# A gated edge pass re-staged: one-hot two superblocks ahead, spreading one ahead, four sums in a row, bins read by one load

## The chip, the core and the metric

The kernel runs on one core of one Trainium2 chip. The metric is device time in microseconds (us) of one execution; lower is better. The kernel before takes 12857.25 us, the median of three runs (12851.33 to 12857.71).

## What is computed

Four graph networks run one after the other on 6250 nodes with 128 features and 100000 edges sorted by their destination: a relational and attention network of three layers (L0), a gated convolution (L1), an attention network with edge scores (L2), and two transformer convolutions (L3). The change reaches all edge passes, and rewrites that of L1:

```python
h = jax.nn.relu(_ln(x @ W1 + b1, g1, bt1))
row, col = (edge_index[0], edge_index[1])
h_src = h[row]
ef = jnp.concatenate([h_src, h[col]], axis=1)
edge_weights = jax.nn.sigmoid(jax.nn.relu(ef @ We1 + be1) @ We2 + be2)[:, 0]
aggr = jax.ops.segment_sum(edge_weights[:, None] * h_src, col, num_segments=n)
```

For L3 there is `rel_t = last_update[src] - t`, `cos(rel_t * Wt + bt)` beside 64 message features of each edge; the kernel makes these edge features in the pass of L1 and stores them.

## The kernel before

Nodes lie in 49 bins of 128, one node of a bin on each partition. Edges are padded per bin to groups of 256 (`GT` = 2 tiles of 128 edges); four groups make a superblock of 8 tiles and 1024 slots, and there are `NSUPER` = 110 superblocks. The last superblocks hold filler slots alone. A pass over the edges walks the superblocks. Seven passes do so: three of L0 and one of L2 (`attention_edges`), one of L1 (`gated_edges`), two of L3 (`conv_edges`).

In each pass GpSimd (`gather_rows`) gathers, tile by tile, one row per edge from a table in HBM into a ring of `RING` = 4 row buffers; it goes on with a superblock four later once the sums of the old one are made. The other engines have programs of their own, written out in order, that meet in semaphores alone. `hold` is a wait for an older use of a buffer, `park` a NOP that keeps a wait by itself.

`gated_edges`, one lap for superblock n, with o = n-1:

- DVE: `find_rel` of n (L1963), multiply the rows of o by their gates (L1969), read four bin numbers, add the destination part to the rows of n (L1975), first sum into its bin (L1955), relu and weights (L1981), reduce to the dot (L1984), second sum, one-hot of n+1 (L948), two operations on the angle (L1991, L1993), third and fourth sum.
- TensorE (PE): read four bin numbers, spread the destination rows of n with the flipped one-hot (L1832, 16 matmuls), sum groups 0 and 1 of o (L1868, 8 matmuls), turn `rel` (L1843), transpose the features of o (L1859, 8), make the angle (L1849, 2 matmuls of 512 columns), transpose the one-hot of n+1 (L1823, 8), sum groups 2 and 3.
- ScalarE (ACT): copy of the turned `rel` (L1909), copy of the turned features (L1914), sigmoid (L1918), copy of the flipped one-hot of n+1 (L1901), sine (L1925). Sigmoid and sine each bring a table load with them.
- SyncE (SP): stores one-hot, flipped one-hot and features for the passes of L3 (512 KB each), and loads messages (256 KB).

A bin number is read with `load_bin` (L938): one register load from SBUF, a fused register operation and an assertion of its bounds. It is used as an address on the engine that has read it. In `conv_edges` DVE reads numbers 0 and 1 before the first sum (L1676) and 2 and 3 between the second half of the convolution and the scans; PE reads two and two likewise. In `attention_edges` PE reads four, DVE two and two. ACT reads one per lap.

PSUM: in the gated pass bank 0 takes the flipped one-hot, bank 1 the spread rows and, after them, `rel` and the angle, bank 2 the turned features, and bank 3 two sums at a time.

Of the kernel before, what the change touches and what calls it, by code (L numbers as in the profile page):

```python
# [20 lines left out]
ALU = mybir.AluOpType  # L21
# [888 lines left out]
def superblock_pairs(engine, step):  # L910

    step((0, 0), None)
    for s in range(RING):
        step(after((0, s)), (0, s))
    full = (NSUPER - 1) // RING
    for q in range(1, full):
        for s in range(RING):
            step(after((q, s)), (q, s))
    for s in range(NSUPER - 1 - RING * full):
        step(after((full, s)), (full, s), s < NSUPER - 2 - RING * full)  # L920
    step(None, (full, NSUPER - 1 - RING * full))


# [17 lines left out]
def load_bins(engine, g, u):  # L941
    return [load_bin(engine, g, u, k) for k in range(GPS)]
# [41 lines left out]
def attention_edges(g, name, table, index, scored_edges=False, conv=None):  # L984
# [7 lines left out]
    with Pass(g, name) as p:  # L992
# [53 lines left out]
        with nc.Block() as block:  # L1046
# [130 lines left out]
            def _(act):  # L1177
# [17 lines left out]
                def step(n, m, o):  # L1195
# [22 lines left out]
                    if m:  # L1218
                        scale_sums(m, load_bin(act, g, number(m), 0))
# [5 lines left out]
            def _(v):  # L1225
# [90 lines left out]
                def step(n, m, o):  # L1316
# [64 lines left out]
def conv_edges(g, name, conv):  # L1381
# [4 lines left out]
    with Pass(g, name) as p:  # L1386
# [46 lines left out]
        with nc.Block() as block:  # L1433
# [39 lines left out]
            def _(pe):  # L1473
# [67 lines left out]
                def step(p, n, m, o):  # L1541
# [5 lines left out]
                    if p:  # L1547
                        bins = [load_bin(pe, g, number(p), k) for k in range(2)]
                    if m:
                        turn_line(m)  # L1550
                    if p:
                        spread_half(p, 0, bins)
                        bins += [load_bin(pe, g, number(p), k) for k in range(2, GPS)]
# [12 lines left out]
            def _(act):  # L1566
# [10 lines left out]
                def step(p, n, m):  # L1577
# [15 lines left out]
                    scale_sums(m, load_bin(act, g, u, 0))  # L1593
# [3 lines left out]
            def _(v):  # L1597
# [80 lines left out]
                def step(p, n, m, o):  # L1678
# [4 lines left out]
                    if o:  # L1683
                        bins = [load_bin(v, g, number(o), k) for k in range(2)]
                        add_sums(o, 0, bins)
                        add_sums(o, 1, bins)
# [4 lines left out]
                    if o:  # L1691
                        bins += [load_bin(v, g, number(o), k) for k in range(2, GPS)]
# [20 lines left out]
def gated_edges(g):  # L1713
# [4 lines left out]
    with Pass(g, "edges1") as p:  # L1718
# [7 lines left out]
        flippedT = p.buffer("onehotT", (P, ST, P))  # L1726
# [13 lines left out]
        flip_out = p.semaphore("flip_out")  # L1740
        (ring_kept, onehot_made, onehot_flipped, flipped_kept, dst_spread, dst_taken, dot_made, gate_made, rows_weighted,
         sums_made, sums_taken, chain, loaded, rel_made, rel_flipped, relT_kept, angle_ready, angle_made, cos_made,
         feat_flipped, featT_kept) = (
# [3 lines left out]
                 "relT_kept", "angle_ready", "angle_made", "cos_made", "feat_flipped", "featT_kept"))  # L1747
        flip_b, dst_b, feat_b, sum_b = g.bank[0], g.bank[1], g.bank[2], [g.bank[3][:, 0:D], g.bank[3][:, 512:512 + D]]

        angle_b, relT_b = dst_b[:, 0:ST * 64], dst_b[0:ST + 1, 512:512 + P]  # L1750
        rec = g.rec.rearrange("(t p) r -> p t r", p=P)
        with nc.Block() as block:
# [6 lines left out]
            def _(sp):  # L1759
# [5 lines left out]
                def load(q, s):  # L1765
                    u = q * RING + s
                    hold(sp, feat_flipped, u - 1)
                    park(sp)
                    sp.dma_start(feat[s % 2][:, :, 64:128], rec[:, bass.ds(u * ST, ST), 0:64]
                                 ).then_inc(message_in[s % 2], 16)  # L1770

                def store_onehot(q, s):
                    u = q * RING + s
                    sp.wait_ge(flipped_kept, u + 1)
                    park(sp)
                    sp.dma_start(g.onehot_d[:, bass.ds(u * (ST * P), ST * P)],
                                 onehot[s][:, :, :].rearrange("p t c -> p (t c)")).then_inc(onehot_out[s], 16)
                    sp.dma_start(g.flip_d[:, bass.ds(u * (ST * P), ST * P)],
                                 flippedT[:, :, :].rearrange("p t c -> p (t c)")).then_inc(flip_out, 16)

                def store(q, s):
                    u = q * RING + s
                    sp.wait_ge(featT_kept, u + 1)
                    park(sp)
                    sp.dma_start(g.edge_feat[:, bass.ds(u * (ST * P), ST * P)], featT[:, s % 2, :]
                                 ).then_inc(feat_out[s % 2], 16)

                def turn(now, one_on, two_on):

                    if one_on:  # L1790
                        store_onehot(*one_on)
                    if two_on:
                        load(*two_on)
                    store(*now)

                def further(q, s, n):
                    return (q + (s + n) // RING, (s + n) % RING)
                load(0, 0)
                load(0, 1)
                store_onehot(0, 0)  # L1800
                full = (NSUPER - 2) // RING
                for s in range(RING):
                    turn((0, s), further(0, s, 1), further(0, s, 2))
                for q in range(1, full):
                    for s in range(RING):
                        turn((q, s), further(q, s, 1), further(q, s, 2))
                for s in range(NSUPER - full * RING):
                    left = NSUPER - full * RING - s
                    turn((full, s), further(full, s, 1) if left > 1 else None, further(full, s, 2) if left > 2 else None)
                for s in range(2):  # L1810
                    sp.wait_ge(feat_out[s], 16 * NSUPER // 2)
                for s in range(RING):
                    sp.wait_ge(onehot_out[s], 16 * -(-(NSUPER - s) // RING))
                sp.wait_ge(flip_out, 16 * NSUPER)

            @block.tensor
            def _(pe):
                def flip_onehot(n):
                    u = number(n)
                    pe.wait_ge(onehot_made, u + 1)  # L1820
                    hold(pe, flipped_kept, u)
                    for j in range(ST):
                        ins = pe.transpose(flip_b[:, j * P:(j + 1) * P], onehot[n[1]][:, j, :], g.ident[:, :])  # L1823
                    ins.then_inc(onehot_flipped, 1)

                def spread(n, bins):

                    u = number(n)
                    pe.wait_ge(flipped_kept, u + 1)
                    hold(pe, angle_made, u)  # L1830
                    for j in range(ST):
                        ins = pe.matmul(dst_b[:, j * P:(j + 1) * P], flippedT[:, j, :],  # L1832
# [4 lines left out]
                def turn_rel(n):  # L1837

                    u = number(n)
                    pe.wait_ge(rel_made, u + 1)  # L1840
                    pe.wait_ge(dst_taken, u + 1)
# [3 lines left out]
                def make_angle(n):  # L1845

                    pe.wait_ge(relT_kept, number(n) + 1)
# [4 lines left out]
                def flip_features(o):  # L1852

                    u, s = number(o), o[1] % 2
                    pe.wait_ge(cos_made, u + 1)
                    pe.wait_ge(message_in[s], 16 * (o[0] * (RING // 2) + o[1] // 2 + 1))
                    hold(pe, featT_kept, u)
# [826 lines left out]
```

## Time and profile before

| what | us |
|---|---|
| median of three runs | 12857.25 |
| span of the profiled execution | 12856.3 |
| gated pass, first to last dot (L1984) | 6682.1 to 8112.7 |
| PE busy, whole span | 8431.6 (66%) |
| DVE busy | 9131.8 (71%) |
| GpSimd busy | 6799.3 (53%) |
| ACT busy | 3454.2 (27%) |

Busy times are of one profiled execution; register and semaphore instructions are not counted as busy. PEclk, where it stands, is the share of TensorE's full clock that was granted. The three attention passes of L0 lie at about 1900 to 6300 us, the gated pass at 6670 to 8120, the attention pass of L2 at 8400 to 9900, and the two convolution passes at 9966 to 11290 and 11450 to 12750.

### The profile page before, as it was taken

How to read it: one execution, taken by the hardware profiler on the slowest of the kernel's cores; microseconds unless marked ns; L12 is line 12 of the kernel's file. 1: busy time of each engine (PE TensorE's matmuls, PEld its weight loads, DVE VectorE, ACT ScalarE, POOL GpSimd, SP SyncE). 2: the span in 40 equal slices, each digit the busy share in tenths (PEclk: the TensorE clock that was granted, in tenths of full speed). 3: DMA queues.
4: the chain of work that ended last, by engine and by line, in shares of the span. 5: the costliest groups of instructions: out<-in, count | busy, mean ns of one | idle time of the engine just before them, and what ended most of it. 6: DMA issues, size and time to landing. Idle time of an engine off the chain costs nothing. (4 is left out here: it accounts for less than half of the span.)

```text
span 12856.3 us, 187332 instructions
## 1 busy us (share of the span) xinstructions
PE 8431.6 (66%) x50988; PEld 6809.1 (53%) x50988; DVE 9131.8 (71%) x15379; ACT 3454.2 (27%) x7929; POOL 6799.3 (53%) x7047
## 2 busy tenths in 40 slices
PE   3555077776778767787547777357762777767774
PEld 3444035655356543565446665245552777657774
DVE  8665548895488964898656666568876777757776
ACT  0111033332333323333214444223331111111111
POOL 2777007772077730777316666047760666536663
PEclk8555588887888878888767777656665888778886
DMA  4333674443744438444327777212241777847775
GB/s 185 108 108 98 160 319 107 108 107 39 321 112 107 108 59 327 107 108 108 58 78 225 226 225 216 46 49 56 56 48 48 225 231 228 205 136 231 230 228 128
DMA packets 825851, 1885.66 MB, mean 147 GB/s; under 512 B 378601, under 2 KB 437430, under 8 KB 785512
## 3 DMA queue, kind: packets, MB, share of 16 engines
q0 software_dynamic: 306624, 795.04, 26.4%
q1 hardware_dynamic: 518312, 1079.56, 23.9%
q8 instruction: 435, 7.13, 0.2%
q14 instruction: 480, 3.93, 0.1%
HBM read 1284.84 MB, written 589.18 MB: 146 GB/s over the span
## 5 line engine op out<-in xcount | busy, mean ns | idle before, releaser
L972 POOL DMA_INDIRECT h<-table,edges_ring x3984 | 3771.7, 947 | 1538.8 <-issue 1172.6
L1147 PE MATMUL bank<-h,edges_onehot 128*128 128x260 f32 (+1 forms) x5312 | 1550.6, 451 | 426.4 <-issue 296.6
L972 POOL DMA_INDIRECT edges_rows<-table,edges_ring x1512 | 1455.2, 962 | 570.9 <-issue 440.0
L1147 PEld LDWEIGHTS bank<-h,edges_onehot 128*128 128x128 f32 x5312 | 1153.9, 249 | 737.7 <-issue 341.9
L2436 POOL DMA_INDIRECT rec<-dst,slots x782 | 842.2, 1077 | 432.8 <-issue 414.2
L1258 DVE TENSOR_TENSOR_SCAN bank<-edges_fresh,edges_top,bank 4x1024 f32<-4x1024 bf16 x440 | 1026.6, 2333 | 3.3 <-PE bank L1122 3.3
L1265 DVE TENSOR_TENSOR_SCAN edges_top<-edges_fresh,bank 4x1024 f32<-4x1024 bf16 x440 | 995.7, 2263 | 0.5 <-issue 0.2
L1122 PE MATMUL bank<-ident,edges_score 128*4 128x128 f32 x3520 | 652.0, 348 | 491.3 <-DVE edges_score L1298 490.2
L972 POOL DMA_INDIRECT acc<-table,edges_ring x664 | 706.0, 1063 | 364.1 <-issue 184.4
L961 POOL COPY edges_ring<-rel_idx 128x64 uint32<-128x64 uint32 (+1 forms) x42 | 10.2, 244 | 1613.3 <-POOLq L154 1613.1
L1487 PE MATMUL bank<-edges_w_e,edge_score 128*128 128x128 f32 x3520 | 842.1, 329 | 0.0
L1191 ACT ACTIVATE edges_narrow_onehot<-edges_onehot 128x1024 bf16<-128x1024 f32 x444 | 469.1, 1057 | 1092.3 <-DVE edges_onehot L948 1090.1
L961 POOL COPY edges_ring<-src_idx 128x64 uint32<-128x64 uint32 (+1 forms) x56 | 13.3, 237 | 1384.9 <-POOLq L154 1324.2
L1314 DVE TENSOR_TENSOR acc<-acc,bank 128x260 f32 (+1 forms) x1760 | 663.4, 377 | 67.9 <-PE bank L1147 15.3
L1487 PEld LDWEIGHTS bank<-edges_w_e,edge_score 128*128 128x128 f32 x3520 | 698.3, 246 | 0.0
L1122 PEld LDWEIGHTS bank<-ident,edges_score 128*4 128x4 f32 x3520 | 322.3, 101 | 676.4 <-DVE edges_score L1298 524.2
L1582 ACT ACTIVATE edges_drop<-bank 128x4 f32<-128x4 f32 x220 | 38.2, 174 | 2204.3 <-PE bank L1525 2204.3
L358 PE MATMUL bank<-source_w_rel,source_curT 128*128 128x512 f32 x1176 | 549.0, 612 | 89.7 <-DVE x L424 32.9
L1147 PE MATMUL bank<-edges_rows,edges_onehot 128*128 128x260 f32 (+1 forms) x1728 | 521.4, 462 | 114.1 <-issue 82.6
L1203 ACT ACTIVATE edges_onehotT<-bank 128x1024 bf16<-128x1024 bf16 x440 | 450.6, 1024 | 519.8 <-PE bank L1082 512.7
L1676 DVE TENSOR_TENSOR acc<-acc,bank 128x132 f32 x880 | 256.0, 291 | 409.8 <-PE bank L1537 330.1
L948 DVE TENSOR_TENSOR edges_onehot<-bank,places 128x1024 f32<-128x1024 f32 x444 | 540.6, 1218 | 0.1
(416 smaller groups left out, 19792.0 us busy)
## 6 DMA issues: line engine op xcount, KB each, us to landing
table<-x SPq DMA_DIRECT2D x154, 1040.0 KB, 8.0
edge_score<-edge_feat SPq DMA_DIRECT2D x220, 512.0 KB, 4.2
edges_onehot<-onehot_d SPq DMA_DIRECT2D x220, 512.0 KB, 3.7
table<-h SPq DMA_DIRECT2D x77, 1040.0 KB, 8.0
table<-source_typed_rows SPq DMA_DIRECT2D x63, 1040.0 KB, 8.1
h<-table,edges_ring POOLq DMA_INDIRECT x3984
onehot_d<-edges_onehot SPq DMA_DIRECT2D x110, 512.0 KB, 3.0
flip_d<-edges_onehotT SPq DMA_DIRECT2D x110, 512.0 KB
```

What stands on the lines that cost most here:

```text
L358: ins = pe.matmul(g.bank[2 + half][:, q * 512:(q + 1) * 512], curT[:, j, :], w_rel[:, r:r + 4, :].rearrange("p r c -> p (r c)"), start=Tru ...
L948: v.tensor_tensor(onehot[:, :, :], place1.unsqueeze(1).to_broadcast([P, ST, P]), g.places[:, tiles_of(u)].unsqueeze(2).to_broadcast([P, ST ...
L972: pool.indirect_dma_start(out=rows[s % R][:, j, :], out_offset=None, in_=table, in_offset=bass.IndirectOffsetOnAxis(ap=ring[:, s * ST + j: ...
L1122: ins = pe.transpose(score_b[0:HEADS, j * P:(j + 1) * P], score[s][:, j, :], g.ident[:, :])
L1147: ins = pe.matmul(sum_b[k % 3], onehot[s][:, j, :], rows[s][:, j, A0:W], start=j == k * GT, stop=j == (k + 1) * GT - 1)
L1191: act.activation(narrow[:, :, :].rearrange("p t c -> p (t c)"), onehot[n[1]][:, :, :].rearrange("p t c -> p (t c)"), ACT.Copy).then_inc(na ...
L1203: act.activation(flippedT[s][:, :, :].rearrange("p t c -> p (t c)"), narrow_b[:, :] if conv is None else flip_b[:, :], ACT.Copy).then_inc( ...
L1258: v.tensor_tensor_scan(score_b[0:HEADS, :], fresh[s][:, 0:SLOTS_SB], score_b[0:HEADS, :], top[1 - s][:, SLOTS_SB - 1:SLOTS_SB], ALU.add, A ...
L1265: v.tensor_tensor_scan(top[s][:, ::-1], fresh[s][:, SLOTS_SB:0:-1], score_b[0:HEADS, ::-1], -BIG, ALU.add, ALU.max).then_inc(top_made, 1)
L1314: v.tensor_tensor(part, part, sum_b[k % 3], ALU.add).then_inc(sums_taken, 1)
L1487: ins = pe.matmul(e_b[half][:, j * P:(j + 1) * P], feat[s][:, tile * P:(tile + 1) * P], w_e[:, :], start=True, stop=True)
L2436: pool.indirect_dma_start(out=rec, out_offset=bass.IndirectOffsetOnAxis(ap=slots[s][0:n, j:j + 1], axis=0), in_=recs[s][0:n, j * REC:(j + ...
```

## The change

- `load_bin` is gone. `load_bins` reads a run of bin numbers with one register-load instruction for all of them, without the register operation and the assertion. All passes use it: DVE and PE read the four numbers of a superblock at once; in the convolution passes this is ahead of the first sum on DVE and ahead of `turn_line` on PE.
- In the gated pass every engine walks `turns_of`: in a turn, o = n-1, f = n+1 and b = n+2. The one-hot is made, flipped, copied and stored for b; the spreading is done for f, a turn before its use.
- PE order of a turn: turn `rel` of n, transpose features of o, angle of n, read bins of f, four sums of o, spread f, flip the one-hot of b.
- DVE order: rel of n, weigh rows of o, read bins of o, add destination part of n, sum 0, relu and weights, sum 1, reduce, one-hot of b, first angle operation, sum 2, second angle operation, sum 3. Sums 0 and 1 wait for group 1, sums 2 and 3 for group 3.
- ACT order is as before, with the copy for b in the place of that for n+1.
- The flipped one-hot has two buffers. The angle and `rel` have bank 2; the turned features share bank 0 with the flipped one-hot; the four sums have four places in bank 3.

```diff
-def load_bin(engine, g, u, k):
-    return engine.value_load(g.bin_row[0:1, bass.ds(u * GPS + k, 1)], min_val=0, max_val=NBINS - 1)
+def load_bins(engine, g, u, first=0, count=GPS):
+    at = g.bin_row[0:1, u * GPS + first:u * GPS + first + count]
+    _, bins = g.nc.values_load_multi_w_load_instructions(
+        at, engines=(engine.engine,), min_val=0, max_val=NBINS - 1, skip_runtime_bounds_check_because=...)
+    return list(bins)
 # conv_edges, DVE
                     if o:
-                        bins = [load_bin(v, g, number(o), k) for k in range(2)]
+                        bins = load_bins(v, g, number(o))
                         add_sums(o, 0, bins)
...
-                    if o:
-                        bins += [load_bin(v, g, number(o), k) for k in range(2, GPS)]
                     if m:
                         scan_both(m)
 # gated_edges
+        def turns_of(engine, step):
+            for i in range(-2, NSUPER + 1):
+                step(*[u if 0 <= u < NSUPER else None for u in (i - 1, i, i + 1, i + 2)])
 # PE
                 def flip_features(o):
+                    pe.wait_ge(cos_made, o + 1)
+                    pe.wait_ge(message_in[o % 2], 16 * (o // 2 + 1))
+                    hold(pe, featT_kept, o)
+                    pe.wait_ge(flipped_kept, min(o + 3, NSUPER))
...
+                def step(o, n, f, b):
+                    if n is not None:
                         turn_rel(n)
+                    if o is not None:
                         flip_features(o)
+                    if n is not None:
                         make_angle(n)
+                    if f is not None:
+                        bins = load_bins(pe, g, f)
+                    if o is not None:
+                        for k in range(GPS):
+                            sum_group(o, k)
+                    if f is not None:
+                        spread(f, bins)
+                    if b is not None:
+                        flip_onehot(b)
 # DVE
                 def take(o, k, bins):
+                    v.wait_ge(sums_made, GPS * o + k // 2 * 2 + 2)
...
+                def step(o, n, f, b):
...
+                    if n is not None:
+                        add_dst(n)
+                    if o is not None:
                         take(o, 0, bins)
+                    if n is not None:
+                        weigh_ends(n)
+                    if o is not None:
                         take(o, 1, bins)
+                    if n is not None:
+                        sum_ends(n)
+                    if b is not None:
+                        onehot_ahead(b)
+                    if n is not None:
+                        find_turns(n)
```

## Rows read from the trace of the kernel before

**Rows 1.** Stretches of the span: us, each engine's busy time, granted clock, DMA share, GB/s.
```profile
6780.00:7980.00 1200.00, 878.77 (x4751) 734.78 (x4751) 762.88 (x1119) 541.93 (x653) 794.19 (x756) 0.76 0.72 225
7980.00:8140.00 160.00, 89.07 (x486) 74.61 (x486) 75.20 (x113) 54.65 (x67) 60.76 (x57) 0.73 0.77 154
9966.00:11180.00 1214.00, 938.96 (x6583) 861.58 (x6583) 917.29 (x2162) 205.38 (x923) 781.39 (x835) 0.82 0.73 226
```

**Rows 2.** Groups of instructions on GpSimd: an attention stretch (2000 to 2800), the gated stretch.
```profile
L972 POOL DMA_INDIRECT h<-table,edges_ring x474 | 448.7, 947 | 149.2 <-issue 140.5 <-POOL edges_ring L961 7.8 <-PE bank L1147 0.9
...
L972 POOL DMA_INDIRECT acc<-table,edges_ring x560 | 595.5, 1063 | 297.4 <-issue 155.7 <-PE bank L1868 133.1 <-POOL edges_ring L961 8.6
```

**Rows 3.** Line L1975, 6780 to 7980: one of its two row buffers; DVE's idle time before both.
```profile
L1975 DVE TENSOR_TENSOR acc<-acc,bank x70: 1220/1222/1223, 6784.1 to 7969.9; 128x1024 f32<-128x1024 f32 x70
...
  issue: 212.7, 88
```

**Rows 4.** Timeline of the gated pass: start, us, engine, line; in brackets idle before, releaser.
```profile
7301.04 2.02 PE L1849 MATMUL bank<-edges_angle_w,edges_relT 9*128 9x512 f32 x2
...
7311.74 1.22 DVE L1975 TENSOR_TENSOR acc<-acc,bank 128x1024 f32<-128x1024 f32 x1 [2.63 <-issue]
7312.88 0.28 DVE L1955 TENSOR_TENSOR acc<-acc,bank 128x128 f32 x1
...
7316.93 1.97 PE L1823 MATMUL bank<-ident,edges_onehot 128*128 128x128 f32 x8 [1.22 <-DVE edges_onehot L948]
...
7318.69 1.91 PE L1868 MATMUL bank<-acc,edges_onehot 128*128 128x128 f32 x8
7318.94 1.02 ACT L1901 ACTIVATE edges_onehotT<-bank 128x1024 f32<-128x1024 f32 x1 [2.01 <-PE bank L1823]
...
7319.98 1.28 ACT L1925 ACT_TABLE_LOAD   x1
...
7320.75 2.44 PE L1832 MATMUL bank<-dst,edges_onehotT 128*128 x16
...
7321.04 1.22 DVE L1969 TENSOR_TENSOR acc<-acc,edges_gate 128x1024 f32<-128x1024 f32 x1
7321.28 0.63 ACT L1925 ACTIVATE edges_feat<-edge_score 128x512 f32<-128x512 f32 x1
...
7323.03 1.06 PE L1868 MATMUL bank<-acc,edges_onehot 128*128 128x128 f32 x8
...
7326.40 1.06 PE L1859 MATMUL bank<-ident,edges_feat 128*128 128x128 f32 x8
...
7327.40 1.12 PE L1849 MATMUL bank<-edges_angle_w,edges_relT 9*128 9x512 f32 x2
```

**Rows 5.** Line L938 (register loads): min/median/max ns; two rows of the gated stretch, two of a convolution.
```profile
L938 DVEq TENSOR_LOAD <-bin_row x373: 296/578/1178, 6780.4 to 7979.1; - x187
...
L938 PEldq TENSOR_LOAD <-bin_row x372: 293/299/1337, 6789.3 to 7977.6; - x186
...
L938 DVEq TENSOR_LOAD <-bin_row x374: 297/301/332, 10002.5 to 11097.6; - x187
...
L938 DVEq FUSED_REGOPS  x374: 190/190/190, 10002.9 to 11098.0; - x187
```

**Rows 6.** Timeline of the first convolution pass, sums and what adds them.
```profile
10603.51 1.17 PE L1537 MATMUL bank<-h,edges_onehot 128*128 128x132 f32 x8
...
10605.08 0.29 DVE L1676 TENSOR_TENSOR acc<-acc,bank 128x132 f32 x1 [0.33 <-PE bank L1537]
...
10606.27 0.19 PE L1513 MATMUL bank<-ones,edges_linked 1*32 1x1 f32 x2 [1.58 <-DVE edges_linked L1618]
...
10620.16 1.97 PE L1537 MATMUL bank<-edges_rows,edges_onehot 128*128 128x132 f32 x8
...
10622.29 0.29 DVE L1676 TENSOR_TENSOR acc<-acc,bank 128x132 f32 x1 [2.07 <-PE bank L1537]
```

More of the change, by code:

```diff
@@ L907, in superblocks @@
     step(None, None, (end, 1))
[L910 to L921, printed above, removed]
 def number(qs):
@@ L933, in tiles_of @@
     return bass.ds(u * ST, ST)
-def load_bin(engine, g, u, k):
-    return engine.value_load(g.bin_row[0:1, bass.ds(u * GPS + k, 1)], min_val=0, max_val=NBINS - 1)
-def load_bins(engine, g, u):
-    return [load_bin(engine, g, u, k) for k in range(GPS)]
+def load_bins(engine, g, u, first=0, count=GPS):
+    at = g.bin_row[0:1, u * GPS + first:u * GPS + first + count]
+    _, bins = g.nc.values_load_multi_w_load_instructions(
+        at, engines=(engine.engine,), min_val=0, max_val=NBINS - 1,
+        skip_runtime_bounds_check_because="the chip bounds every bin number by the last bin where it is made")
+    return list(bins)
 def make_onehot(v, g, u, onehot, onehot_made, place1=None):
@@ L1547, in step @@
                     if p:
-                        bins = [load_bin(pe, g, number(p), k) for k in range(2)]
+                        bins = load_bins(pe, g, number(p))
                     if m:
@@ L1683, in step @@
                     if o:
-                        bins = [load_bin(v, g, number(o), k) for k in range(2)]
+                        bins = load_bins(v, g, number(o))
                         add_sums(o, 0, bins)
@@ L1725, in gated_edges @@
         onehot = [p.buffer(f"onehot{s}", (P, ST, P)) for s in range(RING)]
-        flippedT = p.buffer("onehotT", (P, ST, P))
+        flippedT = [p.buffer(f"onehotT{s}", (P, ST, P)) for s in range(2)]
         we2, be2 = p.buffer("we2", (P, D)), p.buffer("be2", (P, 1))
@@ L1739, in gated_edges @@
         onehot_out = [p.semaphore(f"onehot_out{s}") for s in range(RING)]
[L1740 removed]
+        flip_out = [p.semaphore(f"flip_out{s}") for s in range(2)]
         (ring_kept, onehot_made, onehot_flipped, flipped_kept, dst_spread, dst_taken, dot_made, gate_made, rows_weighted,
[L1742 to L1743 removed]
+         sums_made, sums_taken, chain, loaded, rel_made, rel_flipped, relT_kept, angle_ready, turns_made, angle_made,
+         cos_made, feat_flipped, featT_kept, weighed) = (
              p.semaphore(n) for n in (
@@ L1783, in store, with store_features @@
+                def store_features(u):
                     sp.wait_ge(featT_kept, u + 1)
                     park(sp)
[L1785 to L1806, printed above, removed]
@@ L1807, in _ @@
-                for s in range(NSUPER - full * RING):
-                    left = NSUPER - full * RING - s
-                    turn((full, s), further(full, s, 1) if left > 1 else None, further(full, s, 2) if left > 2 else None)
+                    sp.dma_start(g.edge_feat[:, u * (ST * P):(u + 1) * (ST * P)], featT[:, u % 2, :]
+                                 ).then_inc(feat_out[u % 2], 16)
+                def step(o, n, f, b):
+                    if o is not None:
+                        store_features(o)
+                    if f is not None:
+                        load_message(f)
+                    if b is not None:
+                        store_onehot(b)
@@ new lines, in find_angle, with step @@
+                def find_angle(n):
+                    v.wait_ge(turns_made, n + 1)
+                    hold(v, cos_made, n)
+                    v.tensor_tensor(angle, angle_b, turns, ALU.subtract).then_inc(angle_made, 1)
+                def step(o, n, f, b):
+                    if n is not None:
+                        find_rel(n)
+                    if o is not None:
+                        weigh(o)
+                        bins = load_bins(v, g, o)
+                    if n is not None:
+                        add_dst(n)
+                    if o is not None:
+                        take(o, 0, bins)
+                    if n is not None:
+                        weigh_ends(n)
+                    if o is not None:
+                        take(o, 1, bins)
+                    if n is not None:
+                        sum_ends(n)
+                    if b is not None:
+                        onehot_ahead(b)
+                    if n is not None:
+                        find_turns(n)
+                    if o is not None:
@@ L1995, in step @@
                         take(o, 2, bins)
+                    if n is not None:
+                        find_angle(n)
+                    if o is not None:
                         take(o, 3, bins)
-                    if n:
-                        c.end(L)
-                ahead((0, 0))
-                superblock_pairs(v, step)
+                turns_of(v, step)
 class Shared:
```

220 lines of the change are left out of this document (89 added, 131 removed).

## The prediction, made before the changed kernel was run

> **What bounds the kernel now.** Read the stretches first, because the seven edge passes have different limits [rows 1]; then, for each kind of pass, what its busiest engine waits for.
>
> The attention passes are bound by GpSimd. 474 gathers take 448.7 us and the idle time before them is 149.2 us, 140.5 of it "issue" and only 0.9 us a wait for PE [rows 2]. One gather costs 597.9/474 = 1.26 us, a superblock 10.1 us, and nothing on another engine shortens that.
>
> In the gated pass GpSimd does wait for PE (133.1 us) [rows 2]; without that wait its gathers cost (595.5 + 155.7 + 8.6)/560 = 1.36 us, 10.9 us per lap, a floor below what it does now. The stretch of 1200 us holds 93 laps (the one-hot and the add at L1975 run once in a lap; 70 of the 93 use the buffer shown) [rows 3], so a lap takes 12.90 us. Before L1975 DVE sits idle for 212.7 us, 2.29 us per lap, and the releaser is "issue" [rows 3]: no semaphore, but the four register loads that stand between L1969 and L1975. One such load on DVE has a median of 0.58 us in this pass against 0.30 us in a convolution, and up to 1.18; PE's reach 1.34 [rows 5]. After this gap comes the serial chain of a lap: add, weights, reduce, one-hot on DVE, its flip on PE (L1823), sums 2 and 3 behind the flip, the last adds, and L1969 of the next lap [rows 4].
>
> The end of that pass, 7980 to 8140, runs at 154 GB/s with the DMA engines busy to 0.77 and GpSimd's count falling [rows 1]: gathers set it, and I leave it unchanged. That leaves about 100 laps, (7980 - 6682)/12.90.
>
> In the convolution passes 835 GpSimd instructions lie in 1214 us [rows 1]; at 8 gathers and an eighth of a copy per lap that is 103 laps of 11.8 us, above the gather floor. There the first sum is added 10605.08, though the matmuls end at 10603.51 + 1.17 = 10604.68, 0.40 us before. Where no load stands just ahead of the add, it follows at 10622.29 after 10620.16 + 1.97 = 10622.13: 0.16 us. So 0.24 us per lap belong to the two loads; and PE waits for what follows this add (1.58 us at L1513) [rows 6], so they lie on the path.
>
> **The change part by part: the bins.** A load now costs a register load, a fused operation of 0.19 us and an assertion. Four in a row become one instruction that fills four registers. The trace has no such instruction. From below it is one read, 0.30 us; from above four reads in series, 1.2 us in a quiet pass [rows 5], 2.3 us where DVE does it in the gated pass [rows 3]. The nearest row is the single load, but four registers are surely no cheaper; I take the middle, 0.75 us, where two loads with their extras now take about 1.0 to 1.2 us. In a convolution lap this gives back 0.2 of the 0.24 us; at 0.30 us all of it, at 1.2 us nothing. Two passes with 103 such laps each: 0.2 x 206 = 41 us, bounds 0 and 49. Four numbers read on PE, and the loss of the second pair ahead of the scans, lie beside running matmuls and vector work: nothing. In the attention passes DVE and PE save as much, beside GpSimd's 10.1 us: nothing.
>
> The Trainium skill ("Runtime: NRT & Kernel Launch", section on instruction fetch mechanics) states about 200 ns per register for a register load, even in bulk; the single loads here, 0.30 us, are no contradiction, and no row has a bulk one. By that figure an estimate for four is 0.8 to 0.9 us, and the convolution term would stay near 41 us.
>
> **The gated pass, what leaves.** The 2.29 us before L1975 go: one load fits under L1969, 1.22 us, which the engine's sequencer runs ahead of, and the spreading is a turn old. The flip of the one-hot no longer stands before sums 2 and 3. DVE's own work, 762.88/93 = 8.2 us [rows 1], is far below a lap. If nothing else waited, a lap would fall to the gather floor.
>
> **What is late next.** In the new order of PE the features of o are transposed first, and they need the sine of o, which ACT makes at the end of the turn before, behind the copy for b, which needs the flip at the very end of PE's turn. Everything that PE does from the feature transposes to the flip is now in one ring, with ACT's tail. On DVE the ring passes through sum 0, since relu, reduce and one-hot are queued behind it. On a full clock, from rows 4:
> - PE: transposes 1.00 (start of L1859 to start of L1849), angle 1.12, sums 0 and 1 1.06, less 0.2 because the sums issue before the angle's last result lands: 2.98.
> - DVE: 0.16 [rows 6] and then sum 0, weights, sum 1, reduce, one-hot: now 7312.88 to 7316.93 = 4.05 with the same work between, 4.21. Beside it PE makes sums 2 and 3 and spreads: 1.06 + about 2.0, hidden.
> - PE: flip of the one-hot 1.06.
> - ACT: copy, table load, sine, from 7318.94 to 7321.28 + 0.63: 2.97, with two waits 3.05.
>
> Sum 11.30 us. At half clock the transposes take 1.76 (start of L1823 to start of L1868), the angle 2.02, the sums 1.91, the flip 1.97; the middle part is then PE's: 8 sums and 16 spreads at 1.76 per eight, 5.28 less 0.2. That is 5.49 + 5.08 + 1.97 + 3.05 = 15.59 us.
>
> The granted clock of the stretch is 0.76 [rows 1], so PE ran 52% of the time at 2.4 GHz and the rest at 1.2. In the lap shown it is at half in L1823 and L1868, after a pause of PE that ended in a wait for the one-hot, and at full again in the L1868 at 7323.03 [rows 4]. With the same share the new lap is 1/(0.52/11.30 + 0.48/15.59) = 13.0 us; with the 0.82 of a convolution [rows 1] (64% full) 12.5. PE's pauses move into one of some 3 us under ACT's tail, its work becomes one block, so I take the middle, 12.8: 0.1 us less per lap, 10 us in 100 laps, bounds +12 and -40. The gap that the loads leave is filled by the ring, which turns with the half clock far more than the old one did.
>
> PE's own load of four stands in that ring, between angle and sums. Its cover is the transposes and the angle, 2.0 us at full clock and 3.6 at half, after some 0.3 us for the waits ahead of it. At 0.75 us it is hidden. The SP queue has the same DMAs in the same turn; messages are asked for more than a turn before use and the flipped one-hot has two buffers, so the added waits on stores are met early: nothing. PE's spread now waits for the add at L1975 of the same turn, which DVE does before sum 0; behind it only the flip is queued, and that needs DVE's later one-hot anyway. Two more turns of filling, one-hots alone: under 10 us and beside the first gathers; I set nothing.
>
> **Sum.** The span is 12856.3 us, 1 us below the median of 12857.25, so I count from the median: -41 in the convolutions, -10 in the gated pass, 0 elsewhere: 12806 us.
>
> **Rivals.**
> - *PE stays at full clock.* Its work, now in one block, keeps the grant near 1; a lap takes 11.3 us, -160 us, with -41: 12656. Against it: 878.77 of 1200 us busy only earn 0.76 now [rows 1], and the pause under ACT is as long as the present ones. 0.12.
> - *PE's load of four is slow (slower than before).* It comes just when one-hot and flipped one-hot are being stored, 1 MB out of SBUF, and in this pass single loads stretch to 1.2 and 1.34 us [rows 5]. Four reads in series at that price are 4.8 to 5.4 us, at the four of DVE 2.3. It decides from 2.0 - 0.3 = 1.7 us on at full clock. At 3.5 us, between these, 1.8 us at full clock and 0.2 at half, some 1.0 on average, show per lap: +100 us, while four serial reads give the convolutions nothing: about 12950. At 2.3 us, +0.3 per lap, it is 12880. 0.20.
> - *No change.* The load of four costs 1.2 us in the convolutions and the gated lap comes out at 12.9: 12857. 0.23.
>
> **How the numbers follow.** The forecast has the remaining 0.45. Measurements of this kernel can tell 0.2%, 26 us. Of the forecast's cases (0 to 49 us in the convolutions, +12 to -40 in the gated pass) some 0.41 are beyond 26 us, 0.04 within. Faster: 0.41 + 0.12 = 0.53. Same: 0.04 + 0.23 = 0.27. Slower: 0.20. The range: below, forecast with both good bounds is 12768, and half of the full-clock case is taken in, to 12710; above, the slow load at 2.3 us and 10 us more, 12890. Outside lie full clock all the way and a load of over 2.3 us, some 0.18.
>
> **What would show it.** Right: no idle "issue" before the add in the gated pass but idle time before sum 0, released by PE; the feature transposes released by ACT's sine; gated laps near 12.8 with the clock near 0.78; the first add in a convolution 0.16 to 0.2 us after its matmuls; attention laps unchanged. Wrong: a granted clock above 0.9 in the gated pass, or idle time of PE between angle and sums released by "issue", as long as the load. What would make the prediction wrong most easily is the clock: a tenth of it is worth some 0.8 us per lap.

## The result, and the profile after

The changed kernel takes 12925.97 us, the median of four runs (12903.39 to 12937.05), against 12854.29 (12849.08 to 12857.71) of the kernel before on the same chip: a ratio of 1.0053, with a 95% interval of 1.0039 to 1.0068. It is slower by half a per cent, and the prediction (12806 us, faster) was wrong in its sign. The profiled execution has a span of 12916.4 us, 60.1 more than before.

First, where these 60 us lie. The lines show, for the two lines that run once in each lap, minimum/median/maximum ns and the first and last start in us: the reduction to the dot in the gated pass (L1944, L1984 of before), and the reduction in the convolutions (L1635, L1651 of before). Each line shown is the larger of two groups of buffers; the starts of the smaller one lie in between.

```profile
L1944 DVE TENSOR_REDUCE edges_dot<-acc x83: 1210/1214/1220, 6678.5 to 8178.4; 128x8 f32<-128x1024 f32 x83
...
L1635 DVE TENSOR_REDUCE edges_score<-h x166: 1182/1183/1221, 10012.9 to 12797.8; 128x32 f32<-128x1024 f32 x166
```

The same lines of before:

```profile
L1984 DVE TENSOR_REDUCE edges_dot<-acc x83: 1219/1220/1221, 6682.1 to 8112.7; 128x8 f32<-128x1024 f32 x83
...
L1651 DVE TENSOR_REDUCE edges_score<-h x166: 1182/1183/1221, 9948.2 to 12737.2; 128x32 f32<-128x1024 f32 x166
```

The gated pass, first dot to last, went from 1430.6 to 1499.8 us: 69 us longer. The two convolutions together went from 2789.0 to 2784.9: 4 us shorter, where 41 were forecast. Even these 4 us are not shown to come from the change: read the same way, the two convolutions take 2778 to 2801 us in the five kernels here that keep single loads in them, and 2785 to 2801 us in the four with one load (conv_filler apart). The rest of the span is 5 us shorter. So there are two questions: what lengthened the gated lap, and what became of the convolution's gain.

**A gated lap of the changed kernel** (timeline: start, us, engine, line; in brackets the idle time before, and its releaser). It answers to [rows 4]; line numbers are the new ones: L1831 transposes the features, L1821 makes the angle, L1840 the four sums, L1796 flips the one-hot, L1892 is the sine, L1914 adds a sum, L934 makes a one-hot.

```profile
7301.31 0.63 ACT L1892 ACTIVATE edges_feat<-edge_score 128x512 f32<-128x512 f32 x1
...
7301.99 1.97 PE L1831 MATMUL bank<-ident,edges_feat 128*128 128x128 f32 x8 [2.12 <-ACT edges_feat L1892]
7303.89 2.07 PE L1821 MATMUL bank<-edges_angle_w,edges_relT 9*128 9x512 f32 x2
...
7305.89 3.39 PE L1840 MATMUL bank<-acc,edges_onehot 128*128 128x128 f32 x16
...
7308.12 0.29 DVE L1914 TENSOR_TENSOR acc<-acc,bank 128x128 f32 x1 [6.39 <-PE bank L1840]
...
7310.78 1.22 DVE L934 TENSOR_TENSOR edges_onehot<-place,places 128x1024 f32<-128x1024 f32 x1
...
7312.05 1.10 PE L1796 MATMUL bank<-ident,edges_onehot 128*128 128x128 f32 x8 [0.98 <-DVE edges_onehot L934]
...
7313.19 1.02 ACT L1870 ACTIVATE edges_onehotT<-bank 128x1024 f32<-128x1024 f32 x1 [1.98 <-PE bank L1796]
...
7315.52 0.63 ACT L1892 ACTIVATE edges_feat<-edge_score 128x512 f32<-128x512 f32 x1
7316.20 1.97 PE L1831 MATMUL bank<-ident,edges_feat 128*128 128x128 f32 x8 [2.12 <-ACT edges_feat L1892]
```

The ring that the prediction named is there, edge by edge: sine, features, angle, sums, the add on DVE that waits 6.39 us for PE, one-hot, flip, copy, sine. One turn is 7315.52 - 7301.31 = 14.21 us. PE waits 2.12 us for the sine, and what follows this wait, transposes, angle and first sums, goes at half clock: 1.90 and 2.00 us from start to start, and 2.23 us from the first sum to the add (7305.89 to 7308.12), where the prediction had 1.00, 1.12 and 1.06 at full. The flip, after PE's longest run of work, takes 1.10 us, at full.

Not every lap is like this one. The sines of the laps behind it start at 7329.89 and 7342.27, so three laps take 14.21, 14.37 and 12.38 us. This pattern of three goes on through the whole stretch from 6800 to 7800 us, and the mean lap in its timeline is 13.66 us. The third of these laps:

```profile
7329.89 0.63 ACT L1892 ACTIVATE edges_feat<-edge_score 128x512 f32<-128x512 f32 x1
...
7330.57 1.09 PE L1831 MATMUL bank<-ident,edges_feat 128*128 128x128 f32 x8 [2.28 <-ACT edges_feat L1892]
...
7331.59 1.12 PE L1821 MATMUL bank<-edges_angle_w,edges_relT 9*128 9x512 f32 x2
...
7332.65 3.66 PE L1840 MATMUL bank<-edges_rows,edges_onehot 128*128 128x128 f32 x16
```

The granted clock in the block of the first lap, in transposes and angle of the third, and in the sums of the third (a stretch, us, busy time of PE, PE's weight loads, DVE, ACT and GpSimd, PEclk, DMA share, GB/s):

```profile
7302.00:7308.10 6.10, 6.10 (x20) 4.26 (x21) 0.00 (x0) 2.40 (x3) 3.50 (x4) 0.50 0.86 290
...
7330.60:7332.60 2.00, 2.00 (x10) 1.12 (x10) 0.00 (x0) 0.97 (x2) 1.43 (x2) 1.00 1.01 387
7332.90:7336.00 3.10, 3.10 (x15) 3.10 (x16) 1.13 (x2) 1.12 (x1) 2.49 (x3) 0.50 0.99 301
```

In the third lap transposes and angle run at full clock, though PE waited for the sine there too (2.28 us), and the clock falls where the sums begin. From the first sum to the first add all laps take at least 2.16 us: the sums are at half clock in every lap, transposes and angle in two of three.

That the block is slow over many laps is seen in the groups of PE (busy us, mean ns, idle time before with its releaser; 6800 to 7800 us, changed kernel):

```profile
L1840 PE MATMUL bank<-acc,edges_onehot 128*128 128x128 f32 x889 | 201.0, 418 | 0.0
...
L1831 PE MATMUL bank<-ident,edges_feat 128*128 128x128 f32 x584 | 122.6, 379 | 158.7 <-ACT edges_feat L1892 158.7
L1796 PE MATMUL bank<-ident,edges_onehot 128*128 128x128 f32 x584 | 78.6, 278 | 41.3 <-DVE edges_onehot L934 41.3
```

The same groups of before, in the same stretch, and the transpose of `rel` (L1843), ahead of which PE's other idle time lies:

```profile
L1823 PE MATMUL bank<-ident,edges_onehot 128*128 128x128 f32 x624 | 153.3, 427 | 103.6 <-DVE edges_onehot L948 103.5
...
L1859 PE MATMUL bank<-ident,edges_feat 128*128 128x128 f32 x616 | 82.9, 278 | 0.0
...
L1843 PE MATMUL bank<-ident,edges_rel 128*9 128x128 f32 x77 | 20.7, 269 | 161.0 <-issue 161.0
```

Flip and feature transposes are of one shape. Before, the flip took 427 ns each, behind PE's wait for the one-hot, and the feature transposes 278; now the flip takes 278, and the feature transposes 379 on average, which is what two laps of three at half clock give. The half clock has moved to the block behind PE's new wait, and all of that block is in the ring. It doesn't come behind every pause: before, PE also sat idle for 2.1 us per lap ahead of L1843, and the feature transposes that come next were at full clock.

What answers to [rows 2, 3] are the groups of GpSimd's gathers and of two adds on DVE, L1933 being L1975 of before:

```profile
L958 POOL DMA_INDIRECT acc<-table,edges_ring x440 | 451.9, 1027 | 287.0 <-PE bank L1840 153.1 <-issue 126.8 <-POOL edges_ring L947 7.0
...
L1914 DVE TENSOR_TENSOR acc<-acc,bank 128x128 f32 x292 | 82.2, 282 | 425.1 <-PE bank L1840 425.1
...
L1933 DVE TENSOR_TENSOR acc<-acc,bank 128x1024 f32<-128x1024 f32 x55 | 66.9, 1217 | 0.0
```

The idle "issue" before the add is gone, as forecast: 0.0. In its place DVE waits 425.1 us in 73 laps, 5.8 us per lap, for PE's sums, and GpSimd waits for them more than before.

### The profile page after: what moved, and what is told of

Same layout as the page of the kernel before. It is cut to its first block and busy times, and to the rows that moved or that the text cites. A ratio compares the mean times of both kernels' runs of the same rounds, so it can differ in the third digit from the quotient of the medians.

```text
span 12916.4 us, 169184 instructions
## 1 busy us (share of the span) xinstructions
PE 8634.2 (67%) x50988; PEld 6934.1 (54%) x50988; DVE 9073.5 (70%) x15379; ACT 3426.6 (27%) x7929; POOL 6756.2 (52%) x7047
## 5 line engine op out<-in xcount | busy, mean ns | idle before, releaser
L1133 PE MATMUL bank<-h,edges_onehot 128*128 128x260 f32 (+1 forms) x5312 | 1597.0, 461 | 173.1 <-DVE h L1290 131.1
L1133 PEld LDWEIGHTS bank<-h,edges_onehot 128*128 128x128 f32 x5312 | 1190.8, 256 | 469.7 <-DVE h L1290 236.2
L958 POOL DMA_INDIRECT acc<-table,edges_ring x664 | 679.0, 1023 | 430.0 <-PE bank L1840 227.8
L1472 PE MATMUL bank<-edges_w_e,edge_score 128*128 128x128 f32 x3520 | 869.5, 338 | 0.0
L1914 DVE TENSOR_TENSOR acc<-acc,bank 128x128 f32 x440 | 124.0, 282 | 648.1 <-PE bank L1840 647.7
L934 DVE TENSOR_TENSOR edges_onehot<-bank,places 128x1024 f32<-128x1024 f32 x444 | 540.9, 1218 | 0.1
```

The costliest lines, as they stand in the source:

```text
L934: v.tensor_tensor(onehot[:, :, :], place1.unsqueeze(1).to_broadcast([P, ST, P]), g.places[:, tiles_of(u)].unsqueeze(2).to_broadcast([P, ST ...
L958: pool.indirect_dma_start(out=rows[s % R][:, j, :], out_offset=None, in_=table, in_offset=bass.IndirectOffsetOnAxis(ap=ring[:, s * ST + j: ...
L1133: ins = pe.matmul(sum_b[k % 3], onehot[s][:, j, :], rows[s][:, j, A0:W], start=j == k * GT, stop=j == (k + 1) * GT - 1)
L1472: ins = pe.matmul(e_b[half][:, j * P:(j + 1) * P], feat[s][:, tile * P:(tile + 1) * P], w_e[:, :], start=True, stop=True)
```

## The experiments

Each ratio is to the kernel before on the same chip, with its 95% interval. For the gated pass the stretch from 6800 to 7800 us is read in every kernel; the sine runs once in a lap, so 1000 us over its count is the lap, to some 0.1 us. The row of the stretch (us, busy time of PE, PE's weight loads, DVE, ACT and GpSimd, PEclk, DMA share, GB/s) of before, then of after, and the group of the sine in the changed kernel:

```profile
6800.00:7800.00 1000.00, 732.74 (x3956) 612.85 (x3955) 635.72 (x933) 452.51 (x545) 660.66 (x631) 0.76 0.72 225
```
```profile
6800.00:7800.00 1000.00, 755.35 (x3733) 603.20 (x3733) 570.87 (x876) 417.50 (x513) 601.61 (x595) 0.75 0.70 213
```
```profile
L1892 ACT ACTIVATE edges_feat<-edge_score 128x512 f32<-128x512 f32 x73 | 46.0, 629 | 0.8
```

The same two readings for all kernels that change the gated pass:

| kernel | ratio | sines | lap, us | PEclk |
|---|---|---|---|---|
| before | 1 | 78 | 12.8 | 0.76 |
| after | 1.0053 | 73 | 13.7 | 0.75 |
| bins_only | 0.9856 | 92 | 10.9 | 0.83 |
| restage_only | 1.0112 | 70 | 14.3 | 0.74 |
| gated_pe_load | 0.9997 | 78 | 12.8 | 0.76 |
| gated_dve_load | 0.9878 | 89 | 11.2 | 0.83 |
| filler | 0.9934 | 84 | 11.9 | 0.93 |
| takes_late | 0.9969 | 80 | 12.5 | 0.77 |

### The two halves of the change apart

**bins_only** is the kernel before with one load per superblock in every pass and its old order of the gated pass.

```diff
-    return engine.value_load(g.bin_row[0:1, bass.ds(u * GPS + k, 1)], ...)      # load_bin, one by one
+    _, bins = g.nc.values_load_multi_w_load_instructions(at, engines=(engine.engine,), ...)  # load_bins
```

> The kernel before, whose gated pass keeps its old order; only the reading of the bin numbers is that of the change, in all passes. The trace of after gives one load of four 0.34 us. Theory A (the new ring is what costs): without the 2.3 us ahead of the add of the destination part, the old order has no long ring, and a gated lap falls from 12.9 towards the gather floor, 10.9 to 11.6 us: 130 to 200 us less, 12660 to 12730 in all; the convolutions stay within 20 us of before. Rival B (half clock, not the order, sets the gated lap): the gap of the loads becomes another wait, the lap stays at 12.7 to 12.9, and the time is 12830 to 12860.

**restage_only** is the kernel before with the new gated pass, and single loads everywhere.

```diff
 # gated_edges as in the changed kernel, but
+                        bins = load_bins(pe, g, f)     # four single loads, each with its bounds check
```

> The kernel before, with the gated pass of the change, but with single, checked loads of bin numbers in all passes. Theory A (the ring costs, the loads do not count in it): DVE's loads lie in the 5.8 us in which it waits for sum 0, and PE's four, 2 us, beside its transposes and the angle at half clock: a gated lap of 13.6 to 14.0 us, 12920 to 12970. Rival C (PE's load stands in the path): four single loads take 2.0 to 2.7 us there, 0.8 to 1.5 us more than the 1.19 of the one load, and the lap grows by as much, to 14.4 to 15.1: 13010 to 13080.

Measured: bins_only 12648.17 us, ratio 0.9856 (0.9840 to 0.9873); restage_only 12979.72 us, ratio 1.0112 (1.0095 to 1.0129). The loads alone are a gain of 1.4%, a case that the prediction had not priced; the re-staging alone is a loss of 1.1%. On this chip the kernel before takes 12830.59 us, so the ratios are to be compared, not the times. The two parts don't add up: in the new order the one load is worth only the step from 1.0112 to 1.0053. GpSimd's gathers in bins_only, and then PE's sums in restage_only (groups of the stretch):

```profile
L972 POOL DMA_INDIRECT acc<-table,edges_ring x558 | 573.3, 1027 | 175.7 <-issue 156.3 <-PE bank L1864 10.1 <-POOL edges_ring L961 9.3
```

```profile
L1858 PE MATMUL bank<-acc,edges_onehot 128*128 128x128 f32 x838 | 193.7, 425 | 42.5 <-issue 42.3
...
L1858 PE MATMUL bank<-edges_rows,edges_onehot 128*128 128x128 f32 x272 | 63.0, 426 | 13.5 <-issue 13.5
```

With one load the old order has a lap of 10.9 us, and GpSimd hardly waits for PE any more (10.1 us, against 133.1 in [rows 2], a stretch one fifth longer): it is at the floor of 10.9 that the prediction had worked out for the gathers. Rival B is out. Restage_only has a lap of 14.3 us. There PE's four single loads between angle and sums do show, as idle time "issue" before the sums, 42.5 + 13.5 = 56 us or 0.80 per lap; in the changed kernel that idle time is 0.0 (L1840 above). The measured total lies between what the two theories expected, and this row says why: one load is hidden, four are not.

### Whose loads the old order had lost

**gated_pe_load** and **gated_dve_load** put one load into the gated pass of before, on one engine each. `load_all` is the `load_bins` of the changed kernel under another name.

```diff
-                        spread(n, load_bins(pe, g, number(n)))
+                        spread(n, load_all(pe, g, number(n)))     # gated_pe_load: one load
```
```diff
-                        bins = load_bins(v, g, w)
+                        bins = load_all(v, g, w)                  # gated_dve_load: one load
```

> The kernel before, with one change: TensorE reads its four bin numbers in the gated pass by one load (L1874 of before); VectorE's loads and the convolutions keep the single loads. The kernel with one load everywhere was 0.9856 of before, its gated lap 10.8 against 12.9 us. Theory V (VectorE's four loads, which stand between the weighing of the rows and the addition of the far ends, are what the lap lost, 212.7 us over 88 laps before L1975): TensorE's loads lie beside other work, so this kernel stays within 0.3% of before: 12795 to 12865 us, lap 12.6 to 13.0. Rival T (TensorE's loads hold up the spreading and with it the addition): nearly all of the gain comes here: 12640 to 12700 us, lap 10.8 to 11.4.

> The kernel before, with one change: VectorE reads its four bin numbers in the gated pass by one load (L1971 of before); TensorE and the convolutions keep the single loads. Theory V: nearly all of the gain of one load everywhere comes here: 12630 to 12700 us, lap 10.8 to 11.4. Rival T: within 0.3% of before: 12795 to 12865 us, lap 12.6 to 13.0. If both kernels give a part, each load matters once the other is gone.

Measured: gated_pe_load 12854.43 us, ratio 0.9997 (0.9988 to 1.0007); gated_dve_load 12696.85 us, ratio 0.9878 (0.9862 to 0.9895). The groups of the add at the end of DVE's loads (L1984 here, L1975 of before) in the stretch, of before, gated_pe_load and gated_dve_load in turn:

```profile
L1975 DVE TENSOR_TENSOR acc<-acc,bank 128x1024 f32<-128x1024 f32 x58 | 70.8, 1221 | 140.5 <-issue 136.0 <-PE bank L1832 4.5
```

```profile
L1984 DVE TENSOR_TENSOR acc<-acc,bank 128x1024 f32<-128x1024 f32 x58 | 70.8, 1221 | 140.2 <-issue 140.2
```

```profile
L1984 DVE TENSOR_TENSOR acc<-acc,bank 128x1024 f32<-128x1024 f32 x67 | 81.8, 1221 | 82.9 <-PE bank L1841 82.8
```

One load on PE alone changes nothing that can be measured: DVE's idle "issue" stays. One load on DVE alone gives a lap of 11.2 us, and now the same add waits 82.8 us for PE's spreading (L1841), which stands behind PE's single loads. With both, in bins_only, this wait is 32.1 us and the lap 10.9. Theory V holds; PE's loads matter a little, once DVE's are gone.

### The new ring and its clock

**filler** is the changed kernel with 16 transposes of the identity that nothing reads, in PE's wait for the sine.

```diff
+                    if o is not None and n is not None:
+                        hold(pe, angle_made, n)
+                        for j in range(16):
+                            pe.transpose(g.bank[2][:, 0:P], g.ident[:, :], g.ident[:, :])
                     if o is not None:
                         flip_features(o)
```

> The changed kernel with 16 idle transposes of the identity on TensorE in each gated turn, between the turn of rel and the transposes of the features; nobody reads what they write. They fill the pause in which PE waits for the sine. Theory A1 (the ring runs at half clock because of this pause): the granted clock of the gated pass rises from 0.75 to 0.9 or more, the lap falls from 13.64 to 11.3 to 12.0, and the time to 12690 to 12770. Rival D (the ring is as long whatever the clock, or the idle transposes only add to it): the lap is 13.6 or longer, 12925 or more.

**takes_late** is the changed kernel with relu, reduction and one-hot ahead of the first two adds on DVE, so that the one-hot doesn't wait for PE's sums.

```diff
-                    if o is not None:
-                        take(o, 0, bins)
                     if n is not None:
                         weigh_ends(n)
-                    if o is not None:
-                        take(o, 1, bins)
-                    if n is not None:
                         sum_ends(n)
                     if b is not None:
                         onehot_ahead(b)
+                    if o is not None:
+                        take(o, 0, bins)
+                        take(o, 1, bins)
```

> The changed kernel with DVE's order changed in the gated pass: relu and weights, reduce and one-hot come first, and sums 0 and 1 behind the one-hot, so that no vector work of the next step is queued behind a sum of PE. Theory A (the ring passes through DVE's queue at sum 0): the ring is left with PE's own work and ACT's tail, 9.6 us at full and 15.5 at half clock; at a grant of 0.75 to 0.8 a lap of 11.8 to 12.6, 12740 to 12820. Rival E (PE and ACT alone set the lap): no change, 13.6 us and 12915 to 12935.

Measured: filler 12753.14 us, ratio 0.9934 (0.9918 to 0.9951); takes_late 12796.10 us, ratio 0.9969 (0.9959 to 0.9978). The stretch of filler, and its feature transposes:

```profile
6800.00:7800.00 1000.00, 810.79 (x5609) 689.61 (x5606) 652.85 (x1002) 476.89 (x587) 730.85 (x682) 0.93 0.78 243
```
```profile
L1831 PE MATMUL bank<-ident,edges_feat 128*128 128x128 f32 x672 | 90.2, 277 | 16.1 <-ACT edges_feat L1896 16.1
```

More work on PE makes the lap shorter: with its pause filled the clock is 0.93, the feature transposes are back at 277 ns, and the lap falls from 13.7 to 11.9 us. Taking the first sums out of the ring, at an almost unchanged clock of 0.77, gives 12.5. Rivals D and E are out. So the new lap is this ring, and its half clock is worth some 1.8 us of it. Even filled, the new order stays slower than the old one with one load (0.9934 against 0.9856).

### Where the convolution's gain went

**conv_single** is the changed kernel with the old single loads in the convolutions alone.

```diff
-                        bins = load_bins(pe, g, number(p))
+                        bins = [load_bin(pe, g, number(p), k) for k in range(2)]
...                                                                # DVE and ACT likewise
```

> The changed kernel, with the convolutions' loads put back to single ones on all three engines; the gated pass stays as changed. Theory G (the 0.24 us that the convolution lap saves is given back by a lower clock of TensorE): no difference to the changed kernel, 12890 to 12945 us, convolution laps 11.7 at a granted clock of 0.83 against 11.8 at 0.80 to 0.81. Rival H (the saved time is there, and the gated pass lost it): 35 to 50 us slower than the changed kernel, 12945 to 12990 us.

**conv_filler** is bins_only with eight idle transposes on PE in each convolution lap.

```diff
+                    if m and o:
+                        for j in range(8):
+                            pe.transpose(g.bank[2][:, 768:768 + P], g.ident[:, :], g.ident[:, :])
                     if m:
                         turn_line(m)
```

> The kernel with one load everywhere and the gated pass in its old order (12648 us), with eight transposes of the identity that nothing reads, on TensorE in each convolution lap between its load of the bin numbers and the transposes of the linked line. Theory G (the convolution laps are set by TensorE's clock of 0.80, which falls in the pause before these transposes): the clock rises to 0.9 or more and the two passes' laps fall from 11.85 to 10.4 to 11.4 us, by 45 to 145 us a pass: 12360 to 12560 us. Rival H (the laps are set by VectorE's order, whatever the clock): 12640 to 12670 us, and up to 12830 if the eight transposes push the ring back by 0.9 us a lap.

Measured: conv_single 12932.26 us, ratio 1.0054 (1.0037 to 1.0071), the same as the changed kernel's 1.0053; conv_filler 12428.47 us, ratio 0.9664 (0.9648 to 0.9680). A stretch of 1000 us in the first convolution, of before, after, bins_only and conv_filler in turn:

```profile
10050.00:11050.00 1000.00, 776.59 (x5447) 712.49 (x5446) 757.89 (x1788) 170.37 (x765) 647.04 (x692) 0.82 0.73 228
```
```profile
10100.00:11100.00 1000.00, 795.61 (x5476) 729.87 (x5475) 757.85 (x1803) 165.26 (x767) 651.28 (x697) 0.81 0.74 230
```
```profile
9830.00:10830.00 1000.00, 802.70 (x5421) 737.50 (x5421) 749.78 (x1778) 163.03 (x756) 642.93 (x688) 0.80 0.73 227
```
```profile
9840.00:10840.00 1000.00, 804.18 (x6777) 729.64 (x6776) 820.82 (x1977) 182.53 (x846) 716.63 (x765) 0.98 0.80 252
```

In the same stretches, PE's wait for the linked line (us in total, times, longest us), of before, after and conv_filler:

```profile
PE bank L1513 <- DVE edges_linked L1618: 152.7, 85, 4.8
```
```profile
PE bank L1498 <- DVE edges_linked L1602: 131.6, 86, 4.0
```
```profile
PE bank L1512 <- DVE edges_linked L1619: 115.2, 94, 3.6
```

The saved time is there: PE's wait for the line fell from 152.7 to 131.6 us, from 1.80 to 1.53 us per lap. But PE's busy time rose by 19 us, from 776.6 to 795.6, with hardly more matmuls to show for it, 5476 for 5447. One matmul took 145.3 ns of busy time for 142.6, and that is 15 of the 19 us, at a clock of 0.81 for 0.82. With single loads put back into the changed kernel both return (a wait of 158.0 us in 85 laps and 771.5 us busy, at 0.83), and the total stays: rival H is out. The other kernels say the same: in a like stretch the five with single loads in their convolutions have PE busy for 772 to 778 us at 0.82 to 0.83, the four with one load 791 to 807 us at 0.80 to 0.81. Theory G holds for the exchange. Why a shorter wait should lower the clock is not settled by these runs. That these laps follow the clock is shown by conv_filler against bins_only, from which it differs by the eight transposes alone: at 0.98 for 0.80 it runs 94 laps in 1000 us instead of 85, 10.6 us each, and its two convolutions take 2555 us for 2801. This kernel is the fastest of all here, 3.4% below before, though its PE does eight transposes more per lap.

## Why the prediction was wrong, point by point

- **The bound before.** The 2.29 us of "issue" before L1975 [rows 3] were rightly read as DVE's loads and as part of the path: gated_dve_load takes them away and the lap falls by 1.6 us. What was missed is that one load alone, in the old order, reaches the gather floor of 10.9 us: bins_only. The prediction never priced the one load in the old order of the gated pass.
- **The load of four.** 0.75 us was taken between 0.30 and 1.2. Loads of the changed kernel, min/median/max ns, in the gated stretch and in a convolution:

```profile
L925 DVEq TENSOR_LOAD <-bin_row x73: 338/342/346, 6807.4 to 7791.0; - x73
L925 PEldq TENSOR_LOAD <-bin_row x73: 727/1189/1267, 6810.7 to 7794.3; - x73
...
L925 PEldq TENSOR_LOAD <-bin_row x86: 327/331/356, 10101.4 to 11094.2; - x86
```

  In the convolution it is near the lower bound of one read. PE's stretches to a median of 1.19 us in the gated pass, below the 1.7 us from which it would have counted, and the idle time before the sums is 0.0. So the rival "PE's load of four is slow" came near the measured time, with its 12950 us, by a mechanism that did not occur: that is luck. With four single loads, restage_only, it does occur, at 0.80 us per lap.
- **The convolutions, -41 us.** The local step came true in size (0.27 us less of PE's wait per lap, where 0.2 of 0.24 was forecast), and of the total nothing came through that stands out from the spread of equal convolutions, 2778 to 2801 us. The step that failed is "so they lie on the path": it took the rest of the lap as fixed, and PE's matmuls took back most of the saved wait at a lower clock.
- **The gated ring.** Its members and their order were right. Averaged over the stretch's timeline, DVE's part takes 4.18 us (4.21 in the prediction), the flip 1.11 (1.06) and ACT's tail 3.02 (3.05), all at the prices of full clock. The rest is PE's block of transposes, angle and first sums, 5.36 us, for which the prediction had 2.98 at full and 5.49 at half clock. The step that failed is the blend: "With the same share the new lap is 1/(0.52/11.30 + 0.48/15.59)", and after it the choice of 12.8. A share of the whole stretch says nothing of which matmuls get the half clock. It falls on PE's block, behind PE's new wait, while the flip is at full. With the prediction's own terms, half price for the block (5.49) and full price for the rest (4.21 + 1.06 + 3.05), the ring is 13.81 us; the mean lap is 13.66. That these two agree so well is luck in part: the half price was too low, since the laps with all of the block at half clock take 14.2 to 14.4 us, and every third lap has only the sums at half clock and takes 12.4. The block of work did not raise the clock: 0.75, not 0.78.
- **The range.** Its upper end took in a slow load but no ring at half clock beyond +12 us, although [rows 4] show the half clock behind PE's wait for the one-hot, as the prediction itself noted. By its own terms a ring of 13.81 us, 0.91 over 12.90, is +91 us in 100 laps; with the forecast's 41 us off that is 12907, and without them 12948. The range should have reached there.
- **"PE stays at full clock"** did not come by itself; filler comes near it, with a clock of 0.93 and a lap of 11.9 us, where 11.30 was worked out for full clock.
- **Attention passes.** Nothing was expected and nothing is seen: outside the gated pass and the convolutions the span changed by 5 us.

## What to carry to other kernels

Price each step of a serial ring at the clock that the trace shows for it, not at the mean clock of the stretch. When a re-ordering moves TensorE's waits, ask which matmuls will stand behind them, and bound the ring with all of these at half clock: here two laps of three came out so. Cost the parts of a bundled change apart: here one half was worth -1.4% by itself and the other cost more than that back. Where TensorE waits on a path that it sets, idle matmuls in the wait can be worth more than any saved instruction: eight transposes per lap took the convolution laps from 11.8 to 10.6 us.

## What the runs showed of the hardware that was not expected

- A load of four registers takes 0.33 to 0.34 us in a quiet pass, hardly more than the 0.30 of one [rows 5]. The Trainium skill ("Runtime: NRT & Kernel Launch", section on instruction fetch mechanics) states about 200 ns per register even in bulk; by that an estimate for four is 0.8 us, more than twice what these rows show. That page of the Trainium skill has such loads come from HBM; the bin numbers here lie in SBUF, so its figure does not carry over, and these rows say nothing against it.
- The same load on PE took 1.19 us in the gated pass while DVE's took 0.34 in the same stretch. It is not a matter of the engine alone: in the old order, bins_only, the medians of the stretch are 0.96 us on DVE and 0.72 on PE. What makes a load slow there was not tried; the pass's stores out of SBUF are a guess.
- The clock can fall in the middle of a block of work: in every third lap of the changed kernel transposes and angle, right behind PE's wait, had a granted clock of 1.00, and the sums after them 0.50.
- Removing a wait of TensorE's can cost most of it again in clock: 21 us less of wait against 15 us of slower matmuls in 1000 us.
